# Last layer: the 64 scatters of token rows over three slots, expert tiles in slots 4 to 13

**Trace summary.** How to read it: one execution, slowest core, us unless ns; L and a number is a source line. 1 busy time by engine, 2 the same in 40 slices (tenths; PEclk the granted TensorE clock), 3 DMA queues, 4 the chain that set the end, 5 groups by cost and what they waited for, 6 DMA issues and landing times. The chain is left out here.

```text
span 2328.2 us, 32662 instructions
## 1 busy us (share of the span) xinstructions
PE 1904.6 (82%) x10276; PEld 1002.9 (43%) x10276; DVE 1794.2 (77%) x2181; ACT 1386.4 (60%) x2606; POOL 1295.5 (56%) x954
## 2 busy tenths in 40 slices
PE   6798988888898977798874999844788888888876
PEld 5233333333333433344652888632344544445422
DVE  6499999999989999878778999865566655665652
ACT  2676766666666665483355787501566676666654
POOL 5599999999999999721343555546311111121364
PEclk7899999999999988998987999855899999999988
DMA  2354444455544545320030000022223422332112
GB/s 75 97 155 154 157 143 148 146 161 157 152 148 147 156 146 162 112 84 29 1 89 0 1 0 0 21 79 79 85 62 89 131 70 74 101 114 78 39 41 55
DMA packets 156261, 217.53 MB, mean 93 GB/s; under 512 B 31706, under 2 KB 68586, under 8 KB 155498
## 3 DMA queue, kind: packets, MB, share of 16 engines
q1 hardware_dynamic: 152026, 207.41, 29.4%
q0 software_dynamic: 4096, 8.40, 1.3%
HBM read 196.59 MB, written 23.86 MB: 95 GB/s over the span
## 5 line engine op out<-in xcount | busy, mean ns | idle before, releaser
L982 POOL TENSOR_TENSOR m_dBx<-m_du,m_rowB 128x1024 f32<-128x1024 f32 x256 | 603.9, 2386 | 11.1 <-DMA m_rowB<-bc_rows 9.7
L732 PE MATMUL ps<-m_hC,ident 128*128 128x512 f32 x1024 | 514.1, 647 | 107.0 <-DVE m_hC L1064 106.9
L3141 DVE TENSOR_REDUCE a_mx<-ps 128x2 f32<-128x1024 f32 (+2 forms) x320 | 351.1, 1117 | 176.6 <-PE ps L2703 109.1
L2931 ACT ACTIVATE a_pT<-ps 128x512 f32<-128x512 f32 (+2 forms) x640 | 319.2, 557 | 255.4 <-PE ps L2726 200.4
L889 ACT ACTIVATE ps<-m_delta,m_A 128x512 f32<-128x512 f32 x512 | 332.4, 681 | 142.2 <-DVE m_hC L1064 121.6
L732 PEld LDWEIGHTS ps<-m_hC,ident 128*128 128x128 f32 x1024 | 205.1, 207 | 399.5 <-issue 238.1
L3302 POOL TENSOR_SCALAR_AFFINE_SELECT a_pT<-a_pT 128x512 f32<-128x512 f32 x104 | 66.1, 635 | 428.2 <-ACT a_pT L2931 427.6
L1055 DVE TENSOR_TENSOR_SCAN ps<-ps,m_dBx 128x1024 f32<-128x1024 f32 x88 | 201.1, 2285 | 36.5 <-ACT ps L889 36.2
L1064 DVE TENSOR_TENSOR m_hC<-ps,m_rowC 128x1024 f32<-128x1024 f32 x176 | 215.4, 1224 | 16.4 <-issue 0.9
L992 POOL TENSOR_TENSOR m_hC<-m_h,m_rowC 128x1024 f32<-128x1024 f32 x80 | 195.3, 2441 | 48.0 <-DVE m_h L1055 47.8
L1055 DVE TENSOR_TENSOR_SCAN ps<-ps,m_carry,m_dBx 128x1024 f32<-128x1024 f32 x88 | 206.3, 2345 | 9.4 <-ACT m_dBx L914 9.2
(11 more groups left out here) (406 smaller groups left out, 3593.0 us busy)
## 6 DMA issues: line engine op xcount, KB each, us to landing
m_rowB<-bc_rows SPq DMA_DIRECT2D x256, 256.0 KB, 4.0
m_rowC<-bc_rows SPq DMA_DIRECT2D x256, 256.0 KB, 3.4
a_w<-in_L3f_w1T SPq DMA_DIRECT2D x39, 256.0 KB, 2.7
a_w<-in_L3f_w2T SPq DMA_DIRECT2D x39, 256.0 KB, 3.8
expert_rows<-in_zero_rows SPq DMA_DIRECT2D x39, 128.0 KB, 2.6
a_xs<-expert_rows SPq DMA_DIRECT2D x39, 128.0 KB, 2.7
expert_out<-a_y SPq DMA_DIRECT2D x39, 128.0 KB, 3.7
qk_parts<-a_part SPq DMA_DIRECT2D x18, 256.0 KB
```

The source lines that it names most:

```text
L732: mm = pe.matmul(ps[:, bankY + c, :], k.ident[:], hC[:, n % NBUF, c, :], start=False, stop=n % NS == NS - 1)
L982: pool.tensor_tensor(dBx[:, n % NBUF], du[:, i % 2, :, chunk(i, x)], rowB[:, n % 4, :].unsqueeze(1).to_broadcast([P, HALF, CH]), ALU.mult) ...
L2931: act.activation(dst, src, ACT.Exp).then_inc(t_read, 1)
L3141: dve.tensor_reduce(mx[:, c % 2, :, es[0]:es[0] + len(es), t, x // CH], src, AX_X, ALU.max)\
```

**Starting point.**

| | before |
|---|---|
| median of 3 runs | 2338.14 us (2322.46 to 2790.28) |
| the profiled execution: its own time, its span | 2329.98 us, 2328.2 us |
| granted TensorE clock, mean | 0.906 |
| busy: PE, DVE, ACT, POOL | 82%, 77%, 60%, 56% |
| the 64 scatters (line 3316): busy, mean | 62.7 us, 979 ns, from 1552.8 to 1661.5 us |
| chain that ended last: PE, DVE, ACT, unknown queue, DMA | 20%, 6%, 5%, 1%, 1% |

**Reference program.**

```python
xn = _layernorm(x)                       # x: (4, 1024, 128)
x = x + _L3_attn_ref(xn, ...) + _L3_ffn_ref(xn, ...)

# attention
qkv = (x @ W_qkv + b_qkv).reshape(b, s, 16, 24)
logits = jnp.einsum('bshd,bkhd->bhsk', q, k) / np.sqrt(8)
logits = jnp.where(k_pos > q_pos, -jnp.inf, logits)
out = jnp.einsum('bhsk,bkhd->bshd', softmax(logits), v)
return out.reshape(b, s, d) @ W_out + b_out

# experts
probs = softmax(x_flat @ router_w.T)
top_k_probs, top_k_idx = jax.lax.top_k(probs, 2)
top_k_probs = top_k_probs / (top_k_probs.sum(-1, keepdims=True) + 1e-08)
for e in range(8):
    h = new_gelu(x_flat @ w1[e].T + b1[e])          # 512 hidden
    output += cw[:, e:e + 1] * (h @ w2[e].T + b2[e])
```

**Change tried.** Slot 0 issues no scatters, slot 1 ten (one at every second score unit, 23 and 24 before), slots 2 and 3 issue 26 and 28 (17 and none before). In slots 2 and 3 each group's scatters stand behind a wait for that group's exponentials, in slot 3 behind the group's causal mask where it has one. The 39 expert tiles are spread over slots 4 to 13 in place of 3 to 13, and the first four tiles are loaded after the scatters of slot 3 in place of slot 2.

```diff
--- before.py
+++ after.py
@@ -2264,15 +2264,15 @@
 GROUPS = len(TILES)
 SHARE = (2, 2, 1, 1, 2, 2, 2, 2, 2, 2, 1, 1)
 BURST = 4
-FIRST_SLOT, LAST_SLOT = 3, 13
+FIRST_SLOT, LAST_SLOT = 4, 13
 PROJECT = {1: 1, 5: 2, 9: 3}
 PARTS = 7
 PER_SLOT = {s: range((s - FIRST_SLOT) * NTILE // (LAST_SLOT + 1 - FIRST_SLOT),
                      (s + 1 - FIRST_SLOT) * NTILE // (LAST_SLOT + 1 - FIRST_SLOT))
             for s in range(FIRST_SLOT, LAST_SLOT + 1)}
 GATHER = {14: (0,), 15: (1,), 16: (2,), 17: (3,)}
-SPREAD = ((0, 0, 0, 1, 1, 1, 1, 1, 1, 1, 1, 1, 1, 1, 2, 2, 2, 2, 2, 2), (1, 1, 1, 1, 1, 1, 1, 1, 1, 1, 1, 1, 1, 1, 1, 1, 2, 2, 2, 2))
-SCATTER = (1, 1, 2, 2, 2, 2, 2, 2, 2, 1, 0, 0)
+SPREAD = ((0, 0, 0, 0, 0, 0, 0, 0, 0, 0, 0, 0, 0, 0, 0, 0, 0, 0, 0, 0), (0, 1, 0, 1, 0, 1, 0, 1, 0, 1, 0, 1, 0, 1, 0, 1, 0, 1, 0, 1))
+SCATTER = {2: (2, 2, 2, 2, 2, 2, 2, 2, 2, 3, 3, 2), 3: (2, 2, 2, 2, 2, 3, 2, 3, 2, 3, 2, 3)}
 ON_PE = (0, NI - 2, NI - 1)
 
 
@@ -3330,10 +3330,10 @@
                         for g in range(GROUPS):
                             if s - 2 not in ON_PE and g in DIAG:
                                 causal(s - 2, g)
-                            elif s == 2 or s in GATHER:
+                            elif s in SCATTER or s in GATHER:
                                 pool.wait_ge(t_read, after_t(s - 2, g))
-                            if s == 2:
-                                scatter(SCATTER[g])
+                            if s in SCATTER:
+                                scatter(SCATTER[s][g])
                             if s in GATHER:
                                 if s == LAST_SLOT + 1 and g == 0:
                                     for u in range(2):
```

**Estimate beforehand.** In the last layer each slot was taken to run PE, ACT, DVE and GpSimd in a ring, none alone setting its length. Terms -7 +8 +7 +4 -6 gave +6 us on a profiled 2330 us: 2337 us, range 2316 to 2358.

**After the run.** Run time stayed within half a per cent, up by 0.33%.

| | before | after |
|---|---|---|
| median of 33 runs each | 2332.19 us | 2338.71 us |
| ratio, after to before | | 1.0033, 95% interval 1.0019 to 1.0046 |
| the profiled execution's span | 2328.2 us | 2337.7 us |
| last layer, from its first DVE instruction to the end | 839.1 us | 847.2 us |
| busy PE, DVE, ACT, POOL | 82, 77, 60, 56% | 82, 77, 59, 55% |

The kernel is 0.3% slower, 6.5 us by the medians. The ratio is worked out from the fast executions alone (each kernel had two slow ones among its 33), so it differs a little from that of the medians, 1.0028. The 6.5 us are the small sum of two much larger effects.

What follows compares the result with a forecast made beforehand.

Steps and rivals of the forecast that it cites:

- the sum: Whole kernel: -7 +8 +7 +4 -6 = +6 us, added to a profiled 2330 us.
- the 4 us for masks behind scatters: Slot 3: 28 scatters, eight masks and the split keep GpSimd some 42 us in a 38 us slot; cost 4 us.
- the 6 us that thinning slots 0 and 1 gives back: Slots 0 and 1: if scatters cause slot 1's 12.2 us wait on an unknown queue, perhaps 6 us come back.
- Moving the tiles: Slots 3 to 13: three tiles out of slot 3 gain 7 us; later slots pay 1 to 4 us each, about 8.
- The late loads: Slot 4: last scatter starts about at the first mask, loads come some 7 us later, PE waits; cost 7 us.
- strongest way to the other side: Slots 0 to 2: scatters' traffic holds up other engines, over 20 us of waits go, kernel ends at 2318 us.

**Why the prediction came out as it did.**

**The main cause.** The kernel became slightly slower, ratio 1.0033, because the 28 scatters put into slot 3 cost more than the emptied slot 0 gives back. Leaving those 28 out of the changed kernel took it from 2338.7 to 2319.5 us, and shortened slots 3 and 4 from 97.0 to 73.1 us. Leaving the 23 scatters of slot 0 out of the kernel before took it from 2330.6 to 2320.4 us. Moving the tiles to slots 4 to 13 alone left the time where it was (1.0006). In the traces: -13.1 (slot 0), -3.3 (slots 1 and 2), -1.5 (slots 3 to 13 with the tiles moved alone), +25.1 (slots 3 and 4 of the changed kernel, 97.0 us, against 71.9 with the tiles moved alone) give +7.2, and the last layer is 8.1 us longer; the other 0.9 us lie in slots 5 to 17.

**What was forecast, and where it failed.** 2337 us in a range of 2316 to 2358; measured 2338.7, inside it. The direction failed at one step: the sum, a loss of 6 us, was added to the one profiled execution of 2330 us and never set against the median then on the page, 2338.14 us of three runs. Against that median 2337 is a gain of 1 us, while the kernel became slower. Over 33 runs the median before was 2332.19 us, close to the profiled execution, and the loss 6.5 us; three runs were too few to place a change of 6 us. That 2337 came within 2 us of the measured time is luck: two of the sum's terms were less than half of what was measured, the 4 us for masks behind scatters (11.6) and the 6 us that thinning slots 0 and 1 gives back (13.1 in slot 0), and these two errors, 7.6 and 7.1 us, have opposite signs.

**The terms, one by one.**

- Moving the tiles. The prediction let the three tiles taken out of slot 3 gain 7 us and the later slots take about 8 more, 1 to 4 us a tile. Both sides were mis-sized. With the tiles moved alone, slots 3 and 4 gave back 20.2 us and slots 5 to 13, with four tiles more, took 18.7, so -1.5 us net in place of +1. The price of a tile was read from slots 3 and 4, 45.4 us with three tiles and 46.6 with four; but slot 3 held a wait of 2.7 us for the first loads, and PE's granted clock was 0.92 in it. Leaving aside slots 5 and 9 (51.5 and 50.5 us), which also hold a projection, later three-tile slots took 42.2 and 41.3 us, four-tile slots 46.0 to 49.1: a tile is worth about 5 us.
- The late loads. The last scatter moves from before a slot's start to after it, so PE waits for the first tile; priced at 7 us. The mechanism and the size were right: PE waited 9.9 us for the first tile in place of 2.7, and 7.2 is the difference.
- The masks that stand behind scatters in GpSimd's list; priced at 4 us. This was the largest miss on the losing side. PE waited 7.3 us for masks in slot 3, and the backlog ran on into slot 4: with memsets as long as a scatter in the scatters' place (a single run) the two slots were 11.6 us longer than without either. GpSimd's share was summed about rightly, 42 us of work; but it was set against a slot of 38 us, and the slot without tiles and scatters lasts about 31. The 38 us came from slot 2 before, which has scatters of its own and masks on PE.
- Thinning slots 0 and 1; priced at 6 us given back, if scatters hold up the other engines. They do, but the size was under half, and it was read in the wrong slot. Slot 0 became 13.1 us shorter; the 1.7 and 1.6 us of slots 1 and 2 are within the spread between executions. The 12.2 us of the chain on which the term rested were mostly ACT idle for want of work: slot 1 has no exponentials, and slot 2's scores came at 1618.5 us, so only the last 3 us of that piece were a delay. DVE's three waits in slot 0 for a releaser that the profile can't name, 8.9 us, did not enter the sum. With the 13.1 us in place of the 6, and the other terms as they were, the sum would have been about -1.

The prediction's strongest way to the other side, that the scatters' traffic holds up the other engines by over 20 us in slots 0 to 2, came true in kind: these slots became 16.4 us shorter. The kernel still became slower, since slot 3's scatters took more.

The clock went unpriced: slots 3 and 4, in which PE kept being held up, ran at a granted 0.78 and 0.84 after the change, at 1.00, the 2.4 GHz level throughout, with the tiles moved alone. The same 267 matmuls of slot 3 were busy 30.2 us in the one and 23.6 us in the other. That the waits brought the clock down is argued from this, not tried by itself.

**What to carry to other kernels.**

Work that is off the path on an idle engine is free only where the engine stays idle: before moving it, add it up against the length that its new slot will have, and look at what stands behind it in that engine's program order. A hand-off that loads wait for should end early in a slot, since PE meets the first use at the slot's start. When a change moves several things, measure each alone: here slot 0's scatters gone (-10 us), the tiles moved (about +1) and slot 3's scatters added (+19), each with an interval of some 5 us to either side, hid behind a difference of 6.5 us. The changed kernel without slot 3's scatters, 2319.5 us, shows what there is to gain by placing these 28 better: some 19 us at most, if their new place were free. And one trace is one execution: slots with the same program differed by 3 us, and a delay of 9 us stood in slot 0 in one and in slot 1 in another.

**What the runs showed of the hardware.**

Indirect DMAs issued back to back by GpSimd delayed the other engines. In slot 0 DVE waited 12.7 us more, with no DMA issued by SyncE between 1555 and 1587 us and no instruction of GpSimd that DVE depends on; memsets of the same 0.96 us in the same places did nothing (32.5 against 45.9 us), nor did nine scatters with pauses in place of the 23. DVE's maxima took 1.23 us with and without scatters: not the reductions but their starts were late. ACT was held too, 3.8 us in slot 2 of the kernel before and 6.8 in that of the changed one:

```profile
1628.31 1.08 ACT L2931 ACTIVATE a_pT<-ps 128x512 f32<-128x512 f32 x2 [3.77 <-remote]
```

In the whole trace of the kernel before, DVE and ACT wait for such an unnamed releaser only in slots 0 to 2 and again from 2260 us on, among the 64 indirect DMAs with which GpSimd gathers the results in slots 14 to 17; in slots 3 to 13, which have no indirect DMA, there is no such wait. That the gathers delay the engines in the same way is suggested by this and was not tried.

The Trainium skill, on the page "SBUF — State Buffer", section "SBUF: two separate sides", names one contention between the engines, a port pair that DVE (in some of its instructions) and GpSimd lock from each other for whole instructions, and says that PE and ACT never wait on anyone. The memsets agree with it, as the reduction reads PSUM and wasn't held by them. The scatters' delay is of another kind than that lock: it stood in front of the instructions, and ACT had it too. Which path was late (a semaphore's update from PE, or PE itself) stays open.

A scatter's row in the timeline ends long before its data has landed: 0.96 us in the row, 2.23 us in the chain. The Trainium skill, on "Perfetto Trace Analysis", section "DMA Instruction — SWDGE (GPSIMD)", says that the profiler's end is "NOT when the DMA engines finish moving data"; the trace agrees. The waits for landings have to be taken from the chain.
